# A transformer block on eight cores: all engines' work lists put in another order

### What is the reference?

```python
mod = (silu(c) @ wmod).reshape(2, 6, 1, 256)
sa, ca, ga, sb, cb, gb = (mod[:, i] for i in range(6))
ga, gb = sign(ga) * max(|ga|, 0.25), sign(gb) * max(|gb|, 0.25)
h = layernorm(x) * (1 + ca) + sa
xn = layernorm(h) * g_norm
q, k, v = xn @ Wq, (xn @ Wkv)[..., :128], (xn @ Wkv)[..., 128:]
attn = softmax(4 * l2norm(q * 16) @ (4 * l2norm(k)).T)          # 16 heads, one k and v
x = x + ga * (layernorm((attn @ v) @ Wout) * g_out)
h = layernorm(x) * (1 + cb) + sb
top2 = softmax(top_k(h @ router_w.T, 2))
x = x + gb * sum over the 2 experts of top2 * (silu(h @ w1_gate) * (h @ w1_up)) @ w2
```

### Which lines change?

Every engine's job list is permuted and moved between steps, and the jobs are given other PSUM banks to match. The jobs, their instructions and their operands stay what they were. The whole diff:

```diff
--- before.py
+++ after.py
@@ -48,10 +48,10 @@
 
 
 JOB_BANKS = (
-    "ca:S10 cs:S11 xt0:X me0:S00 wm:O1 vr0:S11 xt1:S01 qp00:S00 me1:Y qp01:S01 kv0:S11 xt2:S10 vr1:O1 kv1:X kv2:O1 vr2:O0 qt00:Y xt3:S10 "
-    "qp10:S00 qp11:S10 vr3:O0 xt4:S01 qt01:S11 kv3:Y kt0:S11 kt1:O0 vr4:S01 kv4:S00 qt10:S11 mod1:X mod2:S01 kt2:S10 kt3:O1 qp20:X qt11:O1 "
-    "kt4:O0 qp21:Y qt20:X qt21:Y wo00:X wo01:Y wo02:X wo03:Y qp30:X qp31:Y wo10:X wo11:Y wo12:X qt30:Y wo13:X qt31:X ht0:X lg0:Y wo20:Y "
-    "wo21:X wo22:X wo23:Y z30:X z31:Y wo30:X wo31:Y wo32:X wo33:Y at00:Y ht1:X lg1:X at01:Y at02:X at10:Y at11:X at12:X").split()
+    "ca:O1 cs:O0 xt0:X me0:O1 wm:S01 xt1:O1 vr0:S00 qp00:S11 me1:S10 xt2:Y qp01:X vr1:Y vr2:S10 kv0:S01 kv1:S00 kv2:O1 qp10:Y xt3:S11 xt4:O0 "
+    "qp11:X kt0:S10 vr3:S11 vr4:O0 kv3:S10 kt1:S00 qt00:S11 qt01:S01 kv4:O0 kt2:S00 mod1:Y qt10:S11 qt11:X mod2:O1 kt3:O1 qp20:X kt4:O0 "
+    "qp21:Y qt20:X qt21:Y wo00:X wo01:Y wo02:X wo03:Y qp30:X qp31:Y wo10:Y wo11:X wo12:Y wo13:X qt30:Y qt31:X ht0:Y lg0:Y wo20:X wo21:Y "
+    "wo22:X wo23:Y z30:X z31:Y wo30:X wo31:Y wo32:X wo33:Y at00:X ht1:X lg1:Y at01:X at02:Y at10:Y at11:X at12:Y").split()
 BANK_JOBS = {}
 for _pair in JOB_BANKS:
     _job, _bank = _pair.split(":")
@@ -77,39 +77,37 @@
 
 FIRST_TILES = (0, 1, 2, 4, 6)
 UNITS = ((0,), (1,), (2, 3), (4, 5), (6, 7))
-POOL_ORDER = ["a0", "a1", "q00", "a2", "k0", "q01", "k1", "k2", "q10", "q11", "k3", "k4", "wh0", "wh1", "q20", "q21", "wh2", "wh3", "q30", "q31",
-              "c0", "wl0", "d0", "vh", "wl1", "wl2", "wl3", "vl", "c1", "d1"]
+POOL_ORDER = ["a0", "a1", "q00", "a2", "q01", "k0", "k1", "k2", "q10", "q11", "k3", "k4", "q20", "wh0", "q21", "wh1", "wl0", "q30", "q31", "wh2",
+              "wh3", "c0", "vh", "wl1", "d0", "wl2", "wl3", "vl", "c1", "d1"]
 ROOTS = [name for name in POOL_ORDER if name[0] in "akcd"]
 POOL_ROOTS = [name for name in POOL_ORDER if name[0] == "q"]
 WIDEST = 4
 
 
-PE_START = ["zeroa4", "ca", "cs", "xt0", "zerob1", "zeroc1", "me0", "wm", "vr0", "xt1", "qp00", "me1", "qp01", "kv0", "xt2", "vr1", "kv1", "kv2",
-            "vr2", "qt00", "xt3", "qp10", "qp11", "vr3", "xt4", "qt01", "kv3", "kt0", "kt1", "vr4", "kv4", "qt10", "mod1", "mod2", "kt2", "kt3",
-            "qp20"]
-PE_FIRST = ["qt11", "kt4"]
-PE_MID = {10: ["wo00", "wo01"], 11: ["wo02"], 12: ["qp30"], 17: ["wo10", "wo11"], 18: ["qt30", "wo13"], 21: ["qt31"], 25: ["ht0"],
-          26: ["wo20", "wo21"], 27: ["wo22", "wo23"], 30: ["up0"]}
-PE_AT = {0: ["qp21"], 9: ["qt20", "qt21"], 11: ["wo03"], 14: ["qp31"], 17: ["wo12"], 25: ["lg0"],
-         32: ["z30", "z31", "wo30", "wo31", "wo32", "wo33", "up1", "up2", "at00", "up3", "down00", "ht1", "lg1", "at01", "up4", "at02", "up5", "down01", "up6", "down02", "at10", "at11", "up7", "down10", "at12", "down11", "down12"]}
-
-ACT_START = ["xt0", "gw", "xg0", "za2", "xt1", "qp00", "qp01", "kv0", "xt2", "kv1", "za3", "qt00", "kv2", "xt3", "vh0", "qp10", "za4", "qp11",
-             "qt01", "xt4", "vh1", "kt0", "kv3", "kt1", "vh2", "xg1", "kv4", "qt10", "mod1", "vh3", "vh4", "kt2", "kt3", "mod2", "qp20"]
-ACT_MID = {0: ["qt11"], 1: ["kt4"], 9: ["oc0"], 10: ["qt20", "qt21"], 13: ["qp30"], 26: ["ht0", "wn2"]}
-ACT_AT = {1: ["qp21"], 12: ["wn0"], 15: ["qp31"], 17: ["oc1"], 18: ["wn1", "qt30"], 22: ["qt31"], 25: ["oc2"], 26: ["ex0"], 27: ["wn3", "vn"],
-          29: ["hh0"]}
-ACT_END = ["oc3", "silu0", "silu1", "silu2", "at00", "silu3", "ht1", "hh1", "at01", "ex1", "silu4", "at02", "silu5", "silu6", "at10", "at11",
+PE_START = ["zeroa4", "ca", "cs", "xt0", "zerob1", "zeroc1", "me0", "wm", "xt1", "vr0", "qp00", "me1", "xt2", "qp01", "vr1", "vr2", "kv0", "kv1",
+            "kv2", "qp10", "xt3", "xt4", "qp11", "kt0", "vr3", "vr4", "kv3", "kt1", "qt00", "qt01", "kv4", "kt2", "mod1", "qt10", "qt11", "mod2"]
+PE_FIRST = []
+PE_MID = {1: ["qp21"], 8: ["qt20", "qt21"], 10: ["wo00", "wo01"], 11: ["qp30"], 15: ["qp31"], 18: ["wo10", "wo11", "wo12", "wo13", "qt30", "qt31"],
+          26: ["ht0", "lg0"], 27: ["wo22", "wo23"]}
+PE_AT = {0: ["kt3", "qp20", "kt4"], 10: ["wo02", "wo03"], 26: ["wo20", "wo21"], 31: ["up0"],
+         32: ["z30", "z31", "wo30", "wo31", "wo32", "wo33", "up1", "up2", "at00", "up3", "down00", "ht1", "lg1", "at01", "up4", "at02", "up5", "down01", "up6", "at10", "down02", "at11", "up7", "down10", "at12", "down11", "down12"]}
+
+ACT_START = ["xt0", "gw", "xg0", "xt1", "za2", "qp00", "xt2", "qp01", "xg1", "kv0", "kv1", "za3", "za4", "kv2", "qp10", "xt3", "xt4", "kt0", "vh0",
+             "vh1", "qp11", "vh2", "qt00", "kv3", "kt1", "qt01", "kt2", "kv4", "qt10", "qt11", "vh3", "mod1", "vh4", "mod2"]
+ACT_MID = {1: ["kt3", "qp20", "kt4"], 9: ["oc0"], 10: ["qt20", "qt21"], 12: ["qp30"], 25: ["oc2"]}
+ACT_AT = {1: ["qp21"], 7: ["wn0"], 15: ["wn1", "qp31"], 17: ["oc1"], 19: ["qt30", "qt31", "wn2"], 25: ["wn3", "ht0", "hh0", "ex0"], 29: ["vn"]}
+ACT_END = ["oc3", "silu0", "silu1", "at00", "silu2", "silu3", "ht1", "hh1", "at01", "ex1", "at02", "silu4", "silu5", "silu6", "at10", "at11",
            "silu7", "at12"]
 
-DVE_START = ["zo0", "cs", "sr", "ca", "st2", ">a1", "me0", "zo1", "<a1", "st3", "vr0", "st4", "ws", "me1", ">a2", ">k0", "vr1", "qs00", "<a2", "<k0",
-             ">k1", "vr2", "qt00", ">k2", "ks0", "vl0", "<k1", "ks1", "qs01", "<k2", "vr3", "ks2", "qt01", "qs10", "kt0", "vr4", "vl1", "vl2", ">k3",
-             "qs11", ">k4", "<k3", "ks3", "<k4", "ks4", "vl3", "qt10", "vl4", "kt1", "kt2", "kt3", "rows", "qt11", "kt4"]
-DVE_MID = {7: ["qs21"], 9: ["qt20", "qt21"], 11: ["wo02", "wo03"], 18: ["wo12"], 19: ["<c0"], 20: ["<d0"], 25: ["lg0"], 26: ["wo22", "wo23"],
-           28: ["hl0"]}
-DVE_AT = {0: ["qs20"], 7: ["s0"], 9: ["y0", "wo00", "wo01"], 15: ["s1", "qs30", "qs31"], 17: ["y1", "wo10", "wo11"], 18: ["wo13", ">c0"],
-          19: ["qt30", "x0", ">d0"], 21: ["qt31"], 23: ["s2", "m0"], 25: ["y2", "rw0", "wo20", "wo21"]}
-DVE_END = ["z30", "z31", "wo30", "wo31", "wo32", "wo33", ">c1", "gated0", "gated1", "<c1", "x1", ">d1", "at00", "<d1", "m1", "gated2", "gated3",
-           "hl1", "lg1", "rw1", "at01", "gated4", "gated5", "at02", "gated6", "at11", "at10", "out0", "gated7", "at12", "out1"]
+DVE_START = ["zo0", "sr", "ca", "cs", "st2", ">a1", "zo1", "me0", "<a1", "st3", "vr0", "st4", ">a2", "me1", "ws", "vr1", "<a2", ">k0", ">k1", "vr2",
+             "qs00", "qs01", ">k2", "<k0", "ks0", "<k1", "ks1", "<k2", "kt0", "vr3", "vl0", "vl1", "ks2", "vr4", "vl2", "qs10", "kt1", ">k3", "qt00",
+             "qt01", "qs11", "kt2", ">k4", "<k3", "ks3", "qt10", "<k4", "ks4", "vl3", "qt11", "vl4", "rows", "kt3", "kt4"]
+DVE_MID = {9: ["y0", "wo00", "wo01", "wo02"], 18: ["y1", "wo10", "wo11", "wo12", "wo13", ">c0", "qt30", "qt31", "<c0", "x0"], 26: ["wo22", "wo23"],
+           30: ["hl0"]}
+DVE_AT = {4: ["qs20", "qs21"], 7: ["s0"], 8: ["qt20", "qt21"], 9: ["wo03"], 15: ["s1"], 16: ["qs30"], 17: ["qs31"], 23: ["s2", ">d0"],
+          24: ["<d0", "m0"], 25: ["lg0", "y2", "rw0", "wo20", "wo21"]}
+DVE_END = ["z30", "z31", "wo30", "wo31", "gated0", "wo32", "wo33", ">c1", "gated1", "<c1", "x1", ">d1", "at00", "<d1", "m1", "gated2", "hl1", "lg1",
+           "gated3", "rw1", "at01", "gated4", "at02", "gated5", "gated6", "out0", "at11", "at10", "gated7", "at12", "out1"]
 
 
 def block_program(nc, x_wide, wq, wkv, wout, g_out, w1, w2, wmod, consts, sums, out):
```

### Where does the old version spend its time?

One profiled execution on the slowest core, in us unless ns is written; L12 is line 12 of the kernel. 1 busy time (PEld: TensorE's weight loads), 2 busy tenths in 40 slices (PEclk: granted clock), 3 DMA queues, 4 the chain that ended last, 5 costly groups with the idle time before them and its releaser, 6 DMA issues.

```text
span 188.6 us, 2596 instructions; the slowest of 8 cores (186.4 to 188.6 us)
## 1 busy us (share of the span) xinstructions
PE 177.1 (94%) x836; PEld 138.3 (73%) x836; DVE 154.7 (82%) x321; ACT 116.5 (62%) x227; POOL 45.3 (24%) x77
## 2 busy tenths in 40 slices
PE   6899999999999999999999999969899999889993
PEld 3565858477888888777776787648687877889982
DVE  2468789896999988998989998999899978886261
ACT  3067699789767694776792677587947450348220
POOL 0114865428820000049500225001130000200000
PEclk9999999999999999999999999999999999999999
DMA  6899940007254000000000067952889400000000
GB/s 133 216 342 344 360 156 3 0 0 199 112 155 151 0 7 0 5 0 0 2 7 0 3 100 165 240 109 20 148 156 208 90 0 0 3 0 0 0 31 28
DMA packets 6781, 16.47 MB, mean 87 GB/s; under 512 B 2672, under 2 KB 3184, under 8 KB 6640
## 3 DMA queue, kind: packets, MB, share of 16 engines
q0 software_dynamic: 1584, 8.65, 21.0%
q1 hardware_dynamic: 5184, 7.65, 13.6%
HBM read 15.99 MB, written 0.31 MB: 86 GB/s over the span
## 4 chain that ended last, share of the span: by engine, by line
PE 62%; DVE 19%; DMA 8%; issue 4%; ACT 2%; SPq 2%; POOL 2%; DVEq 0%; ACTq 0%; POOLq 0%
PE pO L1137 14%; PE pS L1115 14%; PE pS L1078 6%; DVE acc L772 4%; PE pO L1091 4%; DMA wmod_sb<-in_wmod 3%; PE pX L1043 3%; DMA z_back<-sums 3%; DVE psums L928 3%; PE pS L1021 3%; DVE plo L918 3%; PE pX L1021 2%; POOL root_y L366 2%; DMA sums<-z_parts 2%; PE pS L1006 1%
## 5 line engine op out<-in xcount | busy, mean ns | idle before, releaser
L1115 PE MATMUL pS<-qT,kT 128*128 128x512 f32 x192 | 51.2, 401 | 0.3 <-DVE qT L706 0.3
L587 ACT ACTIVATE phi<-pS 128x1024 fp32r<-128x1024 f32 x32 | 33.1, 1034 | 22.2 <-PE pS L1115 22.2
L1115 PEld LDWEIGHTS pS<-qT,kT 128*128 128x128 f32 x192 | 35.8, 188 | 9.4 <-issue 1.2
L918 DVE TENSOR_TENSOR plo<-p,phi 128x1024 fp32r<-128x1024 f32 x32 | 38.9, 1221 | 1.1 <-ACT p L593 0.9
L1137 PE MATMUL pO<-phi,v 128*128 128x512 f32 x128 | 36.2, 404 | 0.0
L593 ACT ACTIVATE p<-pS 128x1024 f32<-128x1024 f32 x32 | 33.0, 1031 | 0.4 <-DVE psums L928 0.4
L928 DVE TENSOR_TENSOR psums<-psums,p 128x1024 f32<-128x1024 f32 x24 | 29.3, 1220 | 0.2
L1137 PEld LDWEIGHTS pO<-phi,v 128*128 128x128 f32 x128 | 23.9, 188 | 5.2 <-ACT phi L587 0.2
L366 POOL TENSOR_TENSOR root_y<-root_v,pool_c 128x2 f32<-128x2 f32 (+2 forms) x12 | 10.8, 903 | 54.5 <-DVE root_v L641 52.1
L1137 PE MATMUL pO<-plo,v 128*128 128x512 f32 x64 | 20.0, 394 | 0.0
L1137 PEld LDWEIGHTS pO<-plo,v 128*128 128x128 f32 x64 | 11.8, 188 | 3.5 <-DVE plo L918 1.0
(11 more groups left out here) (214 smaller groups left out, 311.8 us busy)
## 6 DMA issues: line engine op xcount, KB each, us to landing
w_hi<-in_w POOLq DMA_DIRECT2D x4, 704.0 KB, 6.7
w_lo<-in_w POOLq DMA_DIRECT2D x4, 704.0 KB, 7.9
wq_sb<-in_wq SPq DMA_DIRECT2D x4, 512.0 KB, 10.3
wout_sb<-in_wout SPq DMA_DIRECT2D x4, 512.0 KB, 14.3
w_hi<-in_w POOLq DMA_DIRECT2D x1, 1408.0 KB, 8.4
wmod_sb<-in_wmod SPq DMA_DIRECT2D x2, 512.0 KB, 10.3
x_rest<-in_x SPq DMA_DIRECT2D x3, 256.0 KB, 9.3
w_lo<-in_w POOLq DMA_DIRECT2D x1, 768.0 KB, 10.0
```

Of the source, the lines that this page charges most:

```text
L587: nc.scalar.activation(phi[:, t % 3, :].rearrange("p (c n) -> p c n", c=CH), src, ACT.Exp, scale=16.0).then_inc(phi_ready, 1)
L918: nc.vector.tensor_tensor(plo[:, t % 2, :], p32[:, t % 3, :], phi[:, t % 3, :], ALU.subtract).then_inc(plo_ready, 1)
L1115: mm = pe.matmul(pS[t % 2][:, c, :], kT[:, a, j * P:(j + 1) * P], qT[:, g % 2, m, c * BANK:(c + 1) * BANK], start=(s == 0), stop=(s == 2))
```

### How long did it take before?

| | value |
|---|---|
| median of 3 runs | 190.09 us (190.05 to 190.97) |
| the profiled execution's own time | 190.39 us |
| its span on the slowest core (5) | 188.6 us |
| spans of the 8 cores | 186.4 to 188.6 us |
| granted TensorE clock, all cores | 0.998 to 1.000 |
| TensorE matmul busy | 177.1 us, 94% |
| VectorE busy | 154.7 us, 82% |
| ScalarE busy | 116.5 us, 62% |
| GpSimd busy | 45.3 us, 24% |

### What was predicted before the run?

TensorE was taken to bound the kernel where the change acts, so only waits for VectorE could go. Terms -1.6 + 0.6 + 0.5 - 0.2 - 0.5 = -1.2 us, rounded to -1.1, gave 189.0 us, range 187.2 to 191.1.

### Did it help?

The kernel now needs 3.6% more time.

The changed kernel takes 197.26 us (median, 196.38 to 197.70) beside 190.24 us: a ratio of 1.0358 with a 95% interval of 1.0335 to 1.0382, 7 us slower. The forecast was 189.0 us, within 187.2 to 191.1 us, so direction and range both missed. Some executions are longer while the cores of one die show a lower granted clock; the ratios and intervals leave them out.

A forecast was written before the change was run, and what follows sets the result against it.

The forecast's parts named there:

- step 18: Group 1's four projections, both query transposes and the sums' return: TensorE's waits go from 1.0 to about 1.5 us, plus 0.5.
- the loads have landed by then: Clause on step 18: no waiting on loads there; four adds of 1.00 us a pair on two banks pace TensorE.
- The rival named in the prediction: Packed step 18 stalls TensorE 3 us, reordered start loses 1 us: about 191.5 us; slower by over 0.5% given 0.21.
- TensorE's wait of 1.6 us for z_end: Where VectorE turns group 2's sums before finishing z_end: transpose asked for one step later, minus 1.6 us.
- the copy of the transposed rows, hT: After the z_end transpose: logits follow with nothing between, much as the last tile's transpose waits for hT, plus 0.6 us.
- the 0.8 us wait of the up projection: At the end, gated0 ahead of the last adds removes it; second tile's root comes 0.6 us later, so minus 0.2.
- the last stretch: At the end: gated0's move counts minus 0.2 us; the transpose before down02 starts the aT wait earlier, minus 0.5.
- Up to group 1's store: Early part of the kernel: the load phase was taken as unchanged, with no term in the sum.

### Why was the prediction wrong?

**The main cause.** The change also reorders GpSimd's list, and with it the weight loads that GpSimd issues. Bulk loads of 704 KB each are then in flight beside the 16 KB of key sums that go to HBM and back between attention groups, and for which VectorE's adds, and through them TensorE, wait. On the slowest core the return of group 1's sums took 6.7 us instead of 2.6 us and that of group 2's 7.1 us instead of 3.4 us, and group 0's store took 3.6 us instead of 1.4 us. Moving nothing but two of these loads in the old kernel to the place that the change gives them cost 5.1 us (196.02 beside 190.95 us); keeping the whole new order of TensorE, VectorE and ScalarE, but with the loads clear of all three transfers and ScalarE's negations of two weight pieces moved to match, gave 190.50 us beside 191.38 us, faster than before. The regression of 7.0 us is thus that of the loads and not of the compute order. That the overlap lengthens the small transfers is shown by these runs; in which part of the path they hold each other up, the DMA engines or the memory, is not.

**The step that failed** is one clause, on step 18, where group 1's sums return and TensorE was expected to wait 1.5 us: "the loads have landed by then". The loads meant are the return of the sums. The clause holds only with a duration like that of the old trace (2.57 us, in a stretch whose DMA share was 0.04). But that duration belonged to nearly empty DMA engines, and the diff puts loads there: VectorE waited 3.44 us for the return. GpSimd's list was not followed at all: it appears in no term of the sum and in none of the rivals. The reading that would have found it was at hand: the issue of `wh2`, the third high load, now stands behind `q31`, a norm of group 3's queries, which in the old trace starts at 91.2 us, behind a projection that TensorE ended near 90 us, and keeps GpSimd until 93.8 us, so that the load cannot leave before that; the sums' return left at 95.3 us.

**The size of it.** On the slowest core VectorE waited 3.44 us at step 18 and TensorE 3.66 us. Where the forecast had 1.5 us of waits for that step, there were 3.66 + 0.59 = 4.25 us, and 2.18 us more at group 2's return. The table has the median of the eight cores for each stretch of the span, in us, from one execution of each kernel; a stretch ends where the store of a group's sums begins or where the last group's transposes begin.

| stretch up to | before | changed | changed, loads clear | before, two loads moved |
|---|---|---|---|---|
| group 0's store | 66.2 | 65.1 | 67.3 | 65.8 |
| group 1's store | 27.4 | 29.3 | 27.8 | 27.4 |
| group 2's store | 32.4 | 33.4 | 30.0 | 37.6 |
| last transposes | 25.7 | 29.5 | 27.2 | 26.0 |
| the end | 35.9 | 35.2 | 35.1 | 35.8 |

Against the same compute order with its loads clear, the changed kernel loses 1.5, 3.4 and 2.3 us in the three stretches that each hold one group's transfers. Two loads moved in the old kernel cost 5.2 us in the one stretch that they met. The rival named in the prediction, a 3 us stall at step 18, a start that is 1 us worse, and 191.5 us, had the place but not the reason; it missed that the same happens again at group 2, and the start came out 1.1 us shorter.

**The clock.** Behind the 3.66 us in which TensorE did nothing, its granted clock was 0.50 (1.2 of 2.4 GHz) from 107 to 110 us:

```profile
101.05 1.02 PE L1041 MATMUL pY<-wout_sb,oT 128*128 128x256 f32 x4
101.91 1.03 PE L1041 MATMUL pX<-wout_sb,oT 128*128 128x256 f32 x4
106.60 1.71 PE L1041 MATMUL pY<-wout_sb,oT 128*128 128x256 f32 x4 [3.66 <-DVE acc L770]
108.11 1.91 PE L1041 MATMUL pX<-wout_sb,oT 128*128 128x256 f32 x4
109.82 0.87 PE L1025 MATMUL pY<-small,qn 128*128 128x128 f32 x4
```

From their starts to the next one's, the two projections behind the wait took 1.51 and 1.71 us, and one ahead of it 0.86 us. The old kernel with only the two loads moved shows the same fall after a 4.79 us wait. The length of the wait alone does not decide it: at step 18 of the changed kernel one core waited 1.4 us and one 3.23 us without a fall, and one that waited 2.30 us fell to 0.50. With the wait filled by idle matmuls the fall at step 18 was gone and the adds there ended 1.2 us sooner after the return (4.95 us instead of 6.16 us, on different cores), but the kernel was not measurably faster (197.23 us beside 191.38 us, a ratio of 1.0305 with an interval that overlaps the changed kernel's); what the clock adds to the 7 us is not settled.

**What was right, and what only looked so.** With the loads clear of all three transfers TensorE's wait of 1.6 us for z_end (the normed rows that it transposes for the router) goes, and 0.55 us for the copy of the transposed rows, hT, comes (forecast 0.6), the 0.8 us wait of the up projection goes, and the last stretch takes 35.1 us instead of 35.9 us (forecast minus 0.7). Step 18 waits 1.02 us, as much as before, where the forecast had 1.5 us, and an unforeseen wait of 0.63 us for plo (the low part of the exponentials) comes. The terms of the forecast add up to -1.2 us, of which it used -1.1; the kernel with clear loads measured -0.9 us. This nearness is in part luck. Up to group 1's store, which the forecast took as unchanged, this kernel is 1.5 us longer by the table, and behind it 1.7 us shorter, where the forecast had 1.2 us. What the early stretches cost or gave is not traced to single jobs here.

**The page beside the trace.** The Trainium skill's page "DMA: Bandwidth & Descriptors", section "Rules for kernel authors", says that DMAs issued from SyncE and GpSimd are not separate channels but interleave on the same 16 DMA engines. This case agrees: the sums are issued by SyncE and the loads by GpSimd, and beside the loads group 1's return took 2.6 times as long (6.73 us instead of 2.57 us). The Trainium skill's section "Queues, rings and completion order" of the same page has each DMA engine take turns between queues by whole packets. The packets are not seen in these runs, but the return did not always have to wait for the loads' end: group 2's landed at 139.9 us while the loads still moved 220 GB/s until 142 us. For group 1 the return landed at 104.94 us, and the DMA share of the next microsecond was 0.29, the loads' last, so there it landed with them.

### What carries over to other kernels?

Where a kernel has a small transfer that another engine waits for, list what else is in flight in its few microseconds, and treat every queue that issues bulk loads, GpSimd's too, as part of the order under study: a duration read from a trace holds for the traffic that was around it. A schedule whose loads are prefetched far ahead of their use has much freedom in where they go, so put them in the gaps between such transfers and not merely "early enough"; put all of them clear, since here, with two loads moved off group 1's return, group 0's store took 5.45 us instead of 3.56 us.

### What was not expected of the hardware?

- 704 KB loads held up a 16 KB store as well as a read: with three high loads issued from 56.0 us on and a low one at 62.6 us, group 0's store took 5.45 us instead of 1.4 us.
- A load issued by GpSimd at 97.76 us moved no visible data for over 2 us. Here the transfer that collided with it was the one in flight 2 to 8 us after its issue (windows of the changed kernel, core 1; the last two columns are DMA share and GB/s):

```profile
99.00:100.00 1.00, 1.00 (x6) 0.82 (x5) 1.00 (x2) 1.00 (x2) 0.00 (x0) 1.00 0.07 4
100.00:101.00 1.00, 1.00 (x6) 0.84 (x5) 1.00 (x2) 0.21 (x1) 0.00 (x0) 1.00 0.59 106
101.00:102.00 1.00, 1.00 (x6) 0.86 (x6) 0.53 (x1) 0.75 (x1) 0.00 (x0) 1.00 1.18 293
```

- The cost differs between cores of one execution: return and loads were issued at the same distance on cores 0 and 1 (0.86 and 0.84 us), but from the last issue to the landing of group 1's sums core 0 took 4.5 us and core 1 took 6.7 us. The three cores with at most 5.4 us had spans of 189.5 to 191.4 us, the five with 6.3 to 7.1 us had 191.9 to 195.1 us. What makes a core's return long or short isn't shown by these runs.
- One matmul of 512 fp32 columns in the idle filler shows as two records of about 0.44 us each, so seven of them took 6.17 us.
